# Output projection one step later, three staging places, and another order of loads and spreads in an attention and expert kernel

**Trace summary.** The page is one execution under the profiler, slowest core; times in us unless marked ns, Lnnn a source line. Parts: engine busy times, 40 slices in busy tenths (PEclk is TensorE's granted clock), DMA queues, the critical chain, the costliest instruction groups (busy, mean ns, idle before and its releaser), DMA issues.

```text
span 236.4 us, 4114 instructions; the slowest of 8 cores (229.5 to 236.4 us)
## 1 busy us (share of the span) xinstructions
PE 217.9 (92%) x1250; PEld 183.1 (77%) x1250; DVE 183.4 (78%) x390; ACT 171.1 (72%) x361; POOL 174.1 (74%) x235
## 2 busy tenths in 40 slices
PE   7899889999989999999979998999899985999983
PEld 6587769877768877888668878888788965888882
DVE  2888899779857778698857978798849976598954
ACT  2587999669944997678945997688858894399621
POOL 8567829998688969898689959996899676427400
PEclk9999999999999999999999999999999999799998
DMA  5385099347792287717892289419861798020211
GB/s 138 89 199 116 5 186 229 57 132 142 150 209 56 64 179 161 179 44 158 90 262 49 80 193 225 86 47 195 192 149 44 144 218 173 20 73 9 83 44 44
DMA packets 17397, 29.05 MB, mean 123 GB/s; under 512 B 2300, under 2 KB 7136, under 8 KB 17376
## 3 DMA queue, kind: packets, MB, share of 16 engines
q1 hardware_dynamic: 14944, 24.57, 47.4%
q10 hardware_dynamic: 2432, 4.23, 7.0%
HBM read 14.32 MB, written 0.31 MB: 62 GB/s over the span
## 4 chain that ended last, share of the span: by engine, by line
PE 45%; ACT 14%; POOL 10%; issue 10%; DVE 7%; DMA 6%; SPq 4%; ACTq 1%; DVEq 0%; POOLq 0%
PE ps L1035 12%; PE ps L1002 7%; PE ps L1015 6%; PE ps L956 5%; DMA k_c<-k_hi 4%; PE ps L958 4%; PE ps L957 4%; ACT pT_hi L626 4%; ACT prb L615 4%; ACT h_st L591 3%; SPq L350 2%; POOL k_lo L502 2%; DVE pT_lo L793 2%; ACT hid_hi L597 2%; PE ps L1045 1%
## 5 line engine op out<-in xcount | busy, mean ns | idle before, releaser
L782 DVE CUSTOM_DVE_ANT_0 prb<-ps,mask 128x1024 f32<-128x1024 f32 (+1 forms) x64 | 52.2, 817 | 14.5 <-PE ps L1002 14.0
L615 ACT ACTIVATE prb<-prb,nmax 128x1024 f32<-128x1024 f32 (+1 forms) x64 | 53.0, 828 | 13.8 <-DVE nmax L782 12.9
L793 DVE TENSOR_TENSOR pT_lo<-ps,pT_hi 128x256 fp32r<-128x256 f32 (+1 forms) x96 | 54.3, 592 | 11.0 <-ACT pT_hi L626 10.1
L626 ACT ACTIVATE pT_hi<-ps 128x256 fp32r<-128x256 f32 (+1 forms) x96 | 47.8, 515 | 19.5 <-PE ps L1015 19.1
L1015 PE MATMUL ps<-ident,prb 128*128 128x128 f32 x320 | 48.1, 274 | 1.8 <-DVE vv L774 1.1
L1015 PEld LDWEIGHTS ps<-ident,prb 128*128 128x128 f32 x320 | 38.0, 141 | 9.1 <-DVE vv L774 1.7
L1035 PE MATMUL ps<-pT_hi,vv 128*128 128x256 f32 (+2 forms) x120 | 37.5, 329 | 0.0
L1035 PE MATMUL ps<-pT_lo,vv 128*128 128x256 f32 (+2 forms) x120 | 36.3, 324 | 0.0
L1002 PE MATMUL ps<-k_hi,q_zd 128*128 128x256 f32 (+1 forms) x96 | 29.7, 364 | 1.0 <-DVE nmax L782 0.5
L768 DVE SCALAR_TENSOR_TENSOR hid_lo<-h_st,rb,hid_hi 128x512 fp32r<-128x512 f32 x32 | 29.5, 928 | 0.0
L1002 PE MATMUL ps<-k_c,q_zd 128*128 128x256 f32 (+1 forms) x96 | 29.0, 356 | 0.0
(11 more groups left out here) (149 smaller groups left out, 484.9 us busy)
## 6 DMA issues: line engine op xcount, KB each, us to landing
w_raw<-w SPq DMA_DIRECT2D x16, 256.0 KB, 6.7
q_zd<-q_hi SPq DMA_DIRECT2D x15, 256.0 KB, 3.5
k_c<-k_lo SPq DMA_DIRECT2D x15, 256.0 KB, 3.9
k_c<-k_hi SPq DMA_DIRECT2D x15, 256.0 KB, 4.6
r_bc<-recip_rows ACTq DMA_DIRECT2D x15, 256.0 KB, 4.2
g_bc<-gate_rows SPq DMA_DIRECT2D x9, 256.0 KB, 5.4
q_zd<-q_lo SPq DMA_DIRECT2D x16, 128.0 KB, 3.5
wqk_raw<-w_qk SPq DMA_DIRECT2D x8, 128.0 KB, 4.1
```

The lines of the kernel that those rows point to most:

```text
L615: nc.scalar.activation(v, v, ACT.Exp, bias=nmax[:, m], scale=-1.0, accum_out=rsum[:, head % 4, slot:slot + 1]).then_inc(exp_done, 1)
L626: nc.scalar.activation(pT_view(pT_hi[head % 2], unit, c), chunk_view(unit, c), ACT.Copy).then_inc(t_hi, 1)
L782: nc.vector.tensor_tensor_reduce(prb[slot_of(unit)][:, :], score_view(unit), mask[:, NK - n:NK], 1.0, MASKED, ALU.add, ALU.min, nmax[:, m] ...
L793: nc.vector.tensor_tensor(pT_view(pT_lo[head % 2], unit, c), chunk_view(unit, c), pT_view(pT_hi[head % 2], unit, c).bitcast(F32), ALU.subt ...
```

**Starting point.**

| what | value |
|---|---|
| time, median of 3 runs | 239.61 us (239.17 to 243.43) |
| profiled execution, its own time | 238.23 us |
| its span, slowest core | 236.4 us (cores 229.5 to 236.4) |
| TensorE busy | 217.9 us (92%) |
| VectorE busy | 183.4 us (78%) |
| ScalarE busy | 171.1 us (72%) |
| GpSimd busy | 174.1 us (74%) |

**Reference program.**

```python
xn = layernorm(x)                              # x: 4 x 1024 x 128
# attention, 16 heads of 64
q, k, v = xn @ w_q, xn @ w_k, xn @ w_v
q, k = q / 8, k / 8                            # so scores are q @ k.T / 64
att = softmax(where(causal, q @ k.T, -inf))    # per head
a = concat(att @ v) @ w_u + b_u
# mixture of 8 experts, 128 -> 512 -> 128, two chosen per token
x2 = layernorm(xn) * gamma + beta
scores, idx = top_k(softmax(x2 @ Wr + br), 2)
full = [relu(x2 @ W1[e] + b1[e]) @ W2[e] + b2[e] for e in range(8)]
c = [relu(b1[e]) @ W2[e] + b2[e] for e in range(8)]
f = sum(scores * (full[idx] - c[idx] + sum(c)))
return x + a + (xn + f)
```

**Patch.** The output projection of the pair before, and its addition, move from unit 5 to unit 6. Staged queries and keys have three places instead of two. In SyncE's order the load of query and key weights comes first, and the gates' load comes last and waits for another event, as the gated product now overwrites the gates in place. The second spread of a pair step waits for the broadcast of the even head's reciprocals. GpSimd does the bias part before the split of query and key weights, and the output weights' split after the first expert weights and the even head.

```diff
-        qk_st = sb("qk_st", [P, 2, 512])
+        qk_st = sb("qk_st", [P, 3, 512])
...
-        gated = sb("gated", [P, NQ])
...
-                    ([("out", it - 1)] if it else []) + [("pv", 2 * it)] + ([] if it else [("gates", 0)]) + more_qk[0:1],
-                    ([("v", v + 1)] if more_v else []) + more_qk[1:2] + [("y_first", it)],
+                    [("pv", 2 * it)] + ([] if it else [("gates", 0)]) + more_qk[0:1],
+                    ([("out", it - 1)] if it else []) + ([("v", v + 1)] if more_v else []) + more_qk[1:2] + [("y_first", it)],
...
             def load_gates(e):
                 if e >= 2:
-                    sp.wait_ge(y_gated, e - 1)
+                    sp.wait_ge(acc_step, acc_no("y", e - 2))
...
             for it in range(PAIRS):
                 nxt = it + 1 < PAIRS
+                if it + 2 < PAIRS:
+                    load_wqk(it + 2)
                 if it:
                     load_w2(it)
                 if nxt:
                     spread(it + 1, 0)
-                if it + 2 < PAIRS:
-                    load_wqk(it + 2)
                 if it:
                     load_wu(it)
-                    load_gates(it + 1)
                 if nxt:
                     load_w1(it + 1)
                 if it % 2 and it // 2 + 2 < GROUPS:
                     load_wv(it // 2 + 2)
                 if nxt:
+                    sp.wait_ge(ld_r, 16 * (2 * it + 1))
                     spread(it + 1, 1)
+                if it:
+                    load_gates(it + 1)
...
-                src = qk_st[:, n % 2, :]
+                src = qk_st[:, n % 3, :]
...
                 split_w2(it)
                 if it:
                     split_head(2 * it - 1)
+                add_bias_part(it)
                 if it + 2 < PAIRS:
                     split_wqk(it + 2)
-                add_bias_part(it)
-                split_wu(it)
                 if nxt:
                     split_w1(it + 1)
                     split_head(2 * it)
+                split_wu(it)
...
-                if n >= DIRECT + 2:
-                    act.wait_ge(qk_lo, n - 1)
-                nc.scalar.activation(qk_st[:, n % 2, :], ps[:, ring_bank("qk", n), :], ACT.Copy).then_inc(qk_staged, 1)
+                if n >= DIRECT + 3:
+                    act.wait_ge(qk_lo, n - 2)
+                nc.scalar.activation(qk_st[:, n % 3, :], ps[:, ring_bank("qk", n), :], ACT.Copy).then_inc(qk_staged, 1)
...
-                nc.vector.tensor_tensor(gated[:, :], ps[:, O_BANK, :], g_bc[:, e % 2, :], ALU.mult).then_inc(y_gated, 1)
+                gated = g_bc[:, e % 2, :]
+                nc.vector.tensor_tensor(gated, ps[:, O_BANK, :], gated, ALU.mult).then_inc(y_gated, 1)
                 dve.wait_ge(y_gated, e + 1)
-                nc.vector.tensor_tensor(acc[:, :], acc[:, :], gated[:, :], ALU.add).then_inc(acc_step, 1)
+                nc.vector.tensor_tensor(acc[:, :], acc[:, :], gated, ALU.add).then_inc(acc_step, 1)
...
-                    if u == (5 if it < PAIRS - 1 else 3) and it:
+                    if u == (6 if it < PAIRS - 1 else 3) and it:
                         add_out(it - 1)
```

**Estimate beforehand.** TensorE was taken to bound the kernel, busy 217.9 of 236.4 us; idle time of 4.9 + 3.0 = 7.9 us and perhaps half of 2.8 us clock, less new stalls, gave 5.4 us net: 239.6 to 234.2 us, range 230.5 to 239.2 us.

**Effect.** Run time went down by 3.5%.

| kernel | median | ratio to the kernel before, 95% interval |
|---|---|---|
| changed | 232.13 us (231.28 to 232.33, 6 runs) | 0.9649 [0.9597, 0.97] |

What follows compares the result with a forecast made beforehand.

Steps and rivals of the forecast that it cites:

- The main cause: Ahead of the expert's second matrix: TensorE loses 4.9 us because the reciprocals' broadcast, up to 9.2 us, lands late amid other loads.
- The rival: Instead of the hold, the loads' other order, output projection, GpSimd's order or third staging place brings the gain; no chance given.
- The failed step: In each pair step, holding the second head's spread until the broadcast lands, with gates last, was to win back 4.9 us.
- one term of 4.9 us: TensorE's three stalls ahead of the expert's second matrix, to be removed by holding the spread and putting the gates last.
- The sum: On the slowest core, 4.9 + 3.0 = 7.9 us of TensorE idle time, perhaps half of 2.8 us clock; 5.4 us net.
- the 7.9 us that were to be had: TensorE idle time on the slowest core: 4.9 us ahead of the expert's second matrix, 3.0 us ahead of the output projection.
- half of the clock's 2.8 us: On the slowest core, mean clock 0.988 stands for 2.8 us; perhaps half returns with the longest stall.
- The use of the fastest core as a gauge: Cores lie between 229.5 and 236.4 us; the fastest shows roughly what is left when the broadcast comes in time.
- The output projection: Ahead of it TensorE waits 3.0 us for VectorE's subtraction to free the PSUM bank; one step later that bank is free.
- Off the path: Ahead of the staging copies, the third staging place removes 9.6 us of ScalarE's waits, mostly off the path.
- The early query and key weights: In the load order, the earlier query and key load helps only GpSimd; no gain in time was counted.
- The forecast's way to the other side: The held spread lands late and stalls the scores 1.5 us in seven pair steps: 10.5 us against 5.4 gained, 244.7 us.

**Why the prediction was right, and where a step of it failed.**

The prediction was 234.2 us, and 232.13 us were measured, on the side and within the range that it gave.

**The main cause** was named, but one half of the cure was wrongly chosen. In six pair steps the broadcast of the even head's reciprocals (256 KB) took 7.2 to 9.2 us to land on the slowest core. VectorE's normalisation waited for it, 12.4 us in all. TensorE waited behind that for 4.9 us ahead of the expert's second matrix, as this product is written into the bank that the normalisation reads; there were three such stalls, not one in every pair step as the prediction has it. What made the broadcast slow was above all the load of the next gates, 256 KB issued 0.7 to 3.4 us ahead of it and still in flight. Moving that load behind the second spread, and nothing else, took the kernel before from 240.25 to 234.83 us (ratio 0.977, interval 0.969 to 0.985). The longest landing fell from 8.0 to 10.0 us, by core, to 6.0 to 7.6 us, and TensorE's stalls from 0.3 to 4.9 us a core to 0.9 us at most. The rival, that another part of the change carries most of the gain, falls with that run; of what is left of the 8.4 us gained in all, the output projection's place accounts for 2.0 to 2.7 us.

The Trainium skill, page "DMA: Bandwidth & Descriptors", section "Issuing engines are not separate DMA queues", says that transfers started by different engines run on the same 16 DMA engines and interleave. The trace agrees: the broadcast is started by ScalarE and the gates by SyncE, and with both in flight it took 9.2 us, against 3.1 us at its shortest on the same core.

**The failed step** was "the change holds that spread back until the broadcast has landed" as the first of the two cures. With the hold taken out, the changed kernel took 231.44 us against 232.13 us: the hold is not needed once the gates are behind. Alone in the kernel before, the hold did remove TensorE's stalls (0 to 0.5 us a core were left), but it brought 2.3 us (240.25 to 237.91, ratio 0.990, interval 0.981 to 0.998), less than half of what the gates bring by the medians. The gates were still in flight when the broadcast was issued, so that it took up to 6.9 to 8.3 us by core, and the held spread came back later as other waits: ScalarE waited 14.6 to 17.8 us a core for GpSimd ahead of its staging copies, against 7.8 to 15.3 us before, and TensorE 1.3 to 2.7 us a core for these copies, against 0.5 to 2.0 us. The prediction put the hold and the gates' place into one term of 4.9 us, and so the number did not suffer from the wrong choice; that was luck.

**The sum** held on the executions that it was read from. The slowest core's span fell by 6.1 us (236.4 to 230.3 us), against 5.4 us forecast. TensorE's idle time on it fell from 18.5 to 14.7 us (span less busy time), that is by 3.8 us: the 7.9 us that were to be had, less 4.1 us given back, where some 4 us were allowed for. New or longer waits that the profile names come to 3.7 us of these: 1.5 us more for VectorE's reciprocals, 1.2 us for a ring bank and 1.0 us behind late gates. The rest is TensorE's busy time, which fell by 2.3 us for the same 1250 multiplications (217.9 to 215.6 us), where half of the clock's 2.8 us had been counted; not all of it need be the clock, as cores at clock 1.000 also differ by about 1 us in busy time (215.7 and 216.8 us on two of them before). By the ratio over several executions the gain is 8.4 us (0.0351 x 240 us), which is more than on these two. The profiled execution of the kernel before, at 238.23 us, was one of its quicker ones; what the slower ones lost besides is in no trace. The use of the fastest core as a gauge held roughly: it took 229.5 us before, and now all lie between 227.0 and 230.3 us, at a mean clock of 0.996 or more.

**The output projection** one unit later was priced at the 3.0 us for which TensorE waited for its bank. Put back into unit 5 in the changed kernel, the wait returned with 3.6 us on the slowest core, and the time was 234.11 us, 2.0 us above the changed kernel and 2.7 us above the changed kernel without the hold, which ran on the same chip: near the price. But the move also has a cost that the prediction left out. GpSimd may split the next output weights only after that projection, and in GpSimd's old order all its later work of the pair step stands behind this split. With the old order and two staging places the changed kernel took 239.93 us, which is all of the gain, and GpSimd waited 22.5 us for the projection. With two places and the new order it took 232.54 us, so the later projection needs the reordering of GpSimd, which the prediction did not price. Whether the old order loses all of the 7.8 us when the third place is kept was not run.

**Off the path**, as predicted, is the third staging place: without it the changed kernel took 232.54 us, and while ScalarE waited 8.3 us for GpSimd on the slowest core, TensorE waited 0.2 us at most for the copies. Nor is it the only thing that removes ScalarE's waits: with the new order of the loads alone and two places they were 0 to 0.8 us a core. The early query and key weights, which the prediction also put off the path, changed nothing by themselves (239.74 us, against 240.25 us), but this has two parts. They freed GpSimd and ScalarE of some 16 and 7 us of waiting. The broadcast then took up to 11.2 us, and TensorE's stalls ahead of the expert's second matrix went from 4.9 to 6.3 us on the slowest core. So it is not shown that the freed waits are worth nothing, and why the broadcast came later was not isolated.

**The forecast's way to the other side**, a spread that lands too late for the scores, stayed small: with the hold TensorE waited for it 0.5 us at most on any core of the changed kernel.

**What to carry to other kernels.**

When an engine waits for a small broadcast that another engine's loads surround, look for the load issued just ahead of it that is needed latest, and issue that one behind; here this one move was worth some 5.4 of 8.4 us, and a wait that holds back the later traffic was worth less or nothing. A stall that a semaphore removes can come back elsewhere, as with the hold alone: judge such a wait by the time, not by the stall. A job moved later on one engine also releases its operand's buffer later: look for who refills that buffer, and whether anything urgent stands behind the refill in that engine's order. A large wait that disappears need not show in the time (16.3 us of GpSimd here): see what the same edit made later.

**What the runs showed of the hardware.**

A stall of TensorE can cost more than its length. On core 2 before, after 2.54 us of idle time, the multiplications started 0.43 us apart for some 3 us (half rate, 1.2 GHz) and 0.23 us apart again after that (2.4 GHz); timeline, start and length:

```profile
200.47 0.77 PE L956 MATMUL ps<-hid_hi,w_hi 128*128 128x512 f32 x1 [2.54 <-issue]
201.03 0.63 PE L957 MATMUL ps<-hid_lo,w_hi 128*128 128x512 f32 x1
201.46 0.63 PE L958 MATMUL ps<-hid_hi,w_lo 128*128 128x512 f32 x1
...
204.98 0.40 PE L958 MATMUL ps<-hid_hi,w_lo 128*128 128x512 f32 x1
205.22 0.39 PE L956 MATMUL ps<-hid_hi,w_hi 128*128 128x512 f32 x1
```

The granted clock of the window from 195 to 205 us is 0.83, and 0.50 between 200.4 and 203.6 us. The stalls of 1.17 us and 1.20 us in the pair steps at 70 and 123 us were followed by multiplications at the full rate.

The Trainium skill, page "TensorE: Matmul & The Clock Gate", section "Wait — 56ns, not 53.3ns?", gives 426.7 ns between the starts of 512-column multiplications at 1.2 GHz and 215.7 ns at 2.4 GHz. The trace agrees at the low rate (0.43 us) and has about 0.23 us at the high one; the measurement decides.
